# Attention tiles: the last two rounds of a tile stand in the next tile's first steps, three sum buffers, the turned maxima ahead of the first round

## The chip, the cores and the metric

The kernel runs on one core of one Trainium2 chip, as one program that works through four images one after the other. The metric is the device time of one execution in microseconds (us). Five engines work side by side, each with its own list of instructions: TensorE (PE in the profile, with PEld for its weight loads), VectorE (DVE), ScalarE (ACT), GpSimd (POOL) and SyncE (SP), which here only starts DMAs. They wait for one another by semaphores.

## The reference, cut to what matters

Two layers are computed. The change touches the attention of the first one only: 4 images, 4 heads of 32 channels, 4096 positions.

```python
# x: (4, 128, 64, 64); n = 64 * 64 = 4096, HEADS = 4, HD = 32
qkv = jnp.einsum('bhwc,oc->bohw', layernorm(x), qkv_w)
q, k, v = (t.reshape(b, HEADS, HD, n) for t in jnp.split(qkv, 3, axis=1))
scores = jnp.einsum('bhdn,bhdm->bhnm', q, k) / sqrt(HD)
attn = softmax(scores, axis=-1)
out = jnp.einsum('bhnm,bhdm->bhdn', attn, v)
x = x + jnp.einsum('bchw,oc->bohw', out.reshape(b, c, h, w), proj_w) + proj_b
# then: an MLP on x, and a second layer (3x3 conv, a small scan over 8 tokens, group norm)
```

## The kernel before

**Tiles.** In each image the attention is cut into NJ = 32 tiles: one head times 512 query positions. A tile `j` needs the scores of its 512 queries with all 4096 keys, and the work on it runs through UNITS = 16 steps `u`. A unit is 256 keys: two score matmuls (`scores`, L410 in the trace), each 128 keys by 512 queries, into one of two pairs of PSUM banks. ScalarE turns a unit into exponentials with one instruction over 128x1024 (L820) and puts it into one of NB = 8 buffers `p32`.

**Who runs ahead.** In step `u` TensorE first issues the scores of unit `u + 3` (LAG = 3; in steps 13 to 15 these are units 0 to 2 of the next tile). As there are only two pairs of banks, `scores` of unit `v` waits until the exponentials of unit `v - 2` are done (`s_p32`).

**Rounds.** The product with V goes in ROUNDS = 11 rounds (`pv_round`, L425 and L428). A round is three matmuls of 32 rows of output, one for each 128 keys, and one with `ones` that adds up the denominators, four in the four quarters of the array, all into bank OB; being f32, each appears twice in the trace. Rounds 2g and 2g+1 belong to group g of three units. The `ones` matmul reads `acc`, the sum of the group's three units, that GpSimd makes with two adds of 128x1024 (L1273, L1277; the sixth group, with one unit, has one half-size add, L1282). `acc` has two buffers; the first add of group g waits until the rounds of group g - 2 are done (`s_pv`). Before a tile's first round (R0) the bank OB must have been copied out by ScalarE: `copy_sums` (L838), which waits for the tile's last round (R10) and after which come a Ln (L830) and an Exp (L833) that make the reciprocal of the denominators. The three stand behind the exponentials of units 1, 4 and 6 of the next tile (`READ_SUMS`).

**Maxima.** Softmax needs the maximum over the keys for each query; it is taken two tiles ahead. For tile `j + 2` TensorE makes the scores once more, 32 matmuls (`max_tile`, L400), and VectorE reduces each to one column (L1041). They go through a ring of three PSUM banks (`RB3`) in a fixed order (`RING`): each entry waits until the entry three places ahead of it has been read (`s_red`). Four more entries of a tile stand in the same ring: `turn` (TensorE transposes the tile's 128x4 negated maxima, L437; VectorE splits them into two rows `chi` and `clo`, L1055 and L1057, that SyncE sends into `qst`) with the empty entry `none` behind it, `spread` (L442, VectorE L1064) and `project` (L449, VectorE L1073). VectorE begins a tile with `chunk_max` (L1046).

**What sets the order.** There is no scheduler: the order on TensorE is the order in which `attend` calls, step by step, what `step_order(u)` lists. Of the 32 maxima, steps 0 to 2 take one each, later steps mostly 3, 2, 2, and step 14 none. Rounds 0 to 7 stand at steps 3, 4, 6, 7, 9, 10, 12, 13, and the last three, R8, R9 and R10, all in step 15, each behind a maximum. `turn` stands at the end of step 1, `spread` in step 8, `project` in step 11. `heads` and `qchunks` run the tiles: some of them written out, the others as a loop for each head, whose end is behind step 15. The last two tiles of an image have no maxima to make.

Of the kernel before, what the change touches and what calls it, by code (L numbers as in the profile page):

```python
# [51 lines left out]
READ_SUMS = (1, 4, 6)  # L52
# [6 lines left out]
def step_order(u):  # L59

    counts = {"R": (3, 2, 2), "first": (1, 1, 1), "last": (3, 2, 0, 3)}
    n = counts["first"][u] if u < 3 else counts["last"][u - 12] if u >= 12 else counts["R"][u % 3]
    lo = sum(len([m for m in step_order(v) if not isinstance(m, str)]) for v in range(u))
    maxima = list(range(lo, lo + n))
    if u == UNITS - 1:
        return [maxima[0], "R8", maxima[1], "R9", maxima[2], "R10"]
    if u < 3 or u % 3 == 2:
        return maxima
    before = 2 if n == 3 else 1
    return maxima[:before] + [f"R{2 * (u // 3 - 1) + u % 3}"] + maxima[before:]  # L70


def ring_order():

    behind = {1: ["turn", "none"], 8: ["spread"], 11: ["project"]}
    return [what for u in range(UNITS) for what in
            [m for m in step_order(u) if not isinstance(m, str)] + behind.get(u, [])]
# [42 lines left out]
def build(nc, x_in, consts_in, raw_in, out, B):  # L120
# [7 lines left out]
    with ExitStack() as ctx:  # L128
# [33 lines left out]
        acc = take([2, 1024])  # L162
# [135 lines left out]
        def head_base(j):  # L298

            return (j & (NJ - NCH)) * TC  # L300
# [31 lines left out]
        def heads(eng, body):  # L332

            body(0, 0, True, True, True)
            for h in range(HEADS):
                lo, hi = max(h * NCH, 1), min((h + 1) * NCH, NJ - 2)
                with eng.Fori(0, hi - lo) as t:
                    body(t + lo, h, False, True, True)
            body(NJ - 2, HEADS - 1, False, True, False)
            body(NJ - 1, HEADS - 1, False, False, False)  # L340
# [3 lines left out]
        def _(pe):  # L344
# [27 lines left out]
            with pe.Fori(0, B) as b:  # L372
# [42 lines left out]
                def pv_round(j, h, r):  # L415
# [12 lines left out]
                    mm = nc.tensor.matmul(ps[96:128, OB, :], w("ones"), acc[:, g % 2, TC * (r % 2):TC * (r % 2) + TC],  # L428
# [35 lines left out]
                def attend(j, h, first, has_next, has_max):  # L464
                    J = b * NJ + j
                    real = ring_real(first, has_next, has_max)
                    for u in range(UNITS):
                        if u + LAG < UNITS:
                            scores(j, u + LAG, head_base(j))
                        elif has_next:  # L470
                            scores(j + 1, u + LAG - UNITS, head_base(j + 1))
                        for what in step_order(u):
# [979 lines left out]
```

## Time and profile before

| | us |
|---|---|
| three runs, median (lowest, highest) | 6572.1 (6569.3, 6582.3) |
| the profiled execution | 6574.7 |
| its span in the trace | 6572.9 |
| TensorE busy | 5901.9 (90%) |
| GpSimd busy | 4854.7 (74%) |
| VectorE busy | 4736.9 (72%) |
| ScalarE busy | 3535.5 (54%) |

Each image spends some 980 us in attention, where this change lies, and some 650 us in the rest. The views that matter are the busy times of a stretch, and the timeline, which lists what an engine did in order of time; "x2" in it is the number of like instructions merged in a row, and brackets give the idle time ahead of it and who ended that. The last matmul's end is modelled, so steps of TensorE are best read from start to start.

### The profile page before, as it was taken

The page shows a single profiled execution, that of the slowest core. Times are in us where ns is not written, and L with a number is a line of the kernel's source. Part 1 is how long each engine was busy: PE and PEld are TensorE (multiplying, and loading weights), DVE is VectorE, ACT ScalarE, POOL GpSimd, SP SyncE. Part 2 cuts the span into 40 slices and gives each one's busy share as a digit, 9 for nine tenths or more (in the row PEclk, how much of TensorE's full clock was granted, in tenths as well). Part 3 has the DMA queues.
Part 4 walks back from the last instruction along what each step waited for, and adds up shares of the span by engine and source line. Part 5 has one row for each costly group of instructions (what it writes and reads, how often), then busy time and mean ns, then how long its engine had stood idle before and what let it go on. Part 6 is the DMA issues. An engine that isn't in the chain of part 4 may idle for free. (4 is left out here: it accounts for less than half of the span.)

```text
span 6572.9 us, 109905 instructions
## 1 busy us (share of the span) xinstructions
PE 5901.9 (90%) x30544; PEld 2211.5 (34%) x30544; DVE 4736.9 (72%) x6592; ACT 3535.5 (54%) x4150; POOL 4854.7 (74%) x2377
## 2 busy tenths in 40 slices
PE   8999998787899999878799999987879999998786
PEld 2222222454322222245532222224543222222454
DVE  6777773787777777378677777737877777773786
ACT  4555555454465655545446565654544656565453
POOL 2888886698188888569818888857982888885798
PEclk8999999898799999989889999998988999999898
DMA  0000000000000000000000000000000000000000
GB/s 29 0 0 0 0 0 0 1 0 0 26 0 0 0 0 0 0 1 0 0 26 0 0 0 0 0 0 1 0 5 21 0 0 0 0 0 0 1 0 13
DMA packets 7118, 21.81 MB, mean 3 GB/s; under 512 B 2593, under 2 KB 2721, under 8 KB 6817
## 3 DMA queue, kind: packets, MB, share of 16 engines
q1 hardware_dynamic: 6944, 19.62, 0.8%
q8 instruction: 94, 1.54, 0.1%
q14 instruction: 80, 0.65, 0.0%
HBM read 10.96 MB, written 8.39 MB: 3 GB/s over the span
## 5 line engine op out<-in xcount | busy, mean ns | idle before, releaser
L1041 DVE TENSOR_REDUCE arena<-ps 128x1 f32<-128x512 f32 x4096 | 2655.4, 687 | 823.2 <-PE ps L400 794.8
L820 ACT ACTIVATE arena<-ps 128x1024 f32<-128x1024 f32 x2048 | 2044.7, 1024 | 1275.5 <-PE ps L410 1269.5
L1273 POOL TENSOR_TENSOR arena<-arena 128x1024 f32<-128x1024 f32 x640 | 1507.7, 2356 | 563.3 <-PE ps L428 354.9
L1277 POOL TENSOR_TENSOR arena<-arena 128x1024 f32<-128x1024 f32 x640 | 1509.1, 2358 | 98.0 <-ACT arena L820 57.2
L400 PE MATMUL ps<-arena 96*128 (+1 forms) x4096 | 1494.0, 396 | 31.3 <-DVE arena L1041 26.5
L425 PE MATMUL ps<-arena 128*32 128x512 f32 x8192 | 1492.7, 607 | 21.4 <-POOL arena L1277 20.3
L428 PE MATMUL ps<-arena,cst 128*32 128x512 f32 x2816 | 1475.0, 607 | 0.0
L410 PE MATMUL ps<-arena 98*128 (+1 forms) x4096 | 1218.5, 384 | 124.4 <-ACT arena L820 124.4
L1315 POOL TENSOR_TENSOR arena<-arena 128x1024 f32<-128x1024 f32 x448 | 848.3, 1915 | 196.7 <-DVE ps L1167 190.7
L400 PEld LDWEIGHTS ps<-arena 96*128 (+1 forms) x4096 | 396.4, 97 | 1550.6 <-DVE arena L1041 989.6
L921 ACT ACTIVATE ps<-ps 128x1024 f32<-128x1024 f32 x448 | 431.2, 1006 | 667.5 <-PE ps L622 667.2
L410 PEld LDWEIGHTS ps<-arena 98*128 (+1 forms) x4096 | 369.7, 98 | 764.0 <-issue 431.0
L1152 DVE TENSOR_TENSOR arena<-arena,ps 128x1024 f32<-128x1024 f32 x448 | 522.0, 1211 | 137.9 <-ACT arena L916 110.6
L1321 POOL TENSOR_TENSOR arena<-arena 128x1024 f32<-128x1024 f32 x224 | 528.4, 2359 | 15.4
L622 PE MATMUL ps<-negA,arena 32*128 32x512 f32 x1792 | 297.3, 737 | 251.3 <-DVE arena L1176 237.5
L1167 DVE TENSOR_TENSOR ps<-ps,arena 128x1024 f32<-128x1024 f32 x384 | 453.3, 1226 | 86.3 <-ACT ps L921 78.5
L655 PE MATMUL ps<-arena,cst 128*128 128x256 f32 (+2 forms) x1792 | 458.9, 403 | 22.7 <-POOL arena L1321 22.7
L1176 DVE TENSOR_TENSOR arena<-ps,arena 128x1024 f32<-128x1024 f32 x384 | 449.9, 1212 | 0.0
L425 PEld LDWEIGHTS ps<-arena 128*32 128x32 f32 x8192 | 214.0, 108 | 545.4 <-issue 499.1
L655 PEld LDWEIGHTS ps<-arena,cst 128*128 128x128 f32 x1792 | 311.8, 202 | 159.9 <-issue 110.3
L838 ACT ACTIVATE arena<-ps 128x512 f32<-128x512 f32 x128 | 76.4, 597 | 426.3 <-PE ps L428 426.3
L546 PE MATMUL ps<-x,cst 128*128 (+1 forms) x576 | 292.9, 659 | 4.1 <-DVE x L1133 4.1
(122 smaller groups left out, 4955.9 us busy)
## 6 DMA issues: line engine op xcount, KB each, us to landing
x<-x_in SPq DMA_DIRECT2D x16, 512.0 KB, 7.8
out<-arena SPq DMA_DIRECT2D x16, 512.0 KB, 7.4
arena<-arena SPq DMA_DIRECT2D x256, 1.0 KB
cst<-consts_in SPq DMA_DIRECT2D x1, 2320.5 KB, 9.0
arena<-raw_in SPq DMA_DIRECT2D x1, 192.0 KB, 9.0
```

Source lines behind the costliest of these rows:

```text
L400: nc.tensor.matmul(ps[:, bank, :], qst[0:96, ds(j * TC + m // NCH * 128, 128)], kst[0:96, ds(head + m % NCH * TC, TC)], start=True, stop=T ...
L410: mm = nc.tensor.matmul(ps[:, ST + 2 * (u % 2) + t, :], kst[0:98, ds(head + (2 * u + t) * 128, 128)], qst[0:98, ds(j * TC, TC)], start=Tru ...
L425: nc.tensor.matmul(ps[32 * t:32 * t + 32, OB, :], v_block(h, k), p32[:, k // 2 % NB, TC * (k % 2):TC * (k % 2) + TC], start=(r == 0), stop ...
L428: mm = nc.tensor.matmul(ps[96:128, OB, :], w("ones"), acc[:, g % 2, TC * (r % 2):TC * (r % 2) + TC], start=(r == 0), stop=tail)
L655: mm = nc.tensor.matmul(to.rearrange("p (s q e) -> p s q e", s=k, q=RB), w("ident"), of, start=False, stop=(n == FOLDED - 1 and ts != (2, ...
L820: nc.scalar.activation(p32[:, u % NB, :], src, ACT.Exp, scale=SCALE).then_inc(s_p32, 1)
L1041: nc.vector.tensor_reduce(mx[:, m:m + 1], ps[:, bank, :], AX.X, ALU.max).then_inc(s_red, 1)
L1152: nc.vector.tensor_tensor(rows_n_e(states(t, par, pair)), over_n(us[:, par, :], t, pair), over_e(ps[:, BB, :], t, pair), ALU.mult).then_in ...
L1273: nc.gpsimd.tensor_tensor(acc[:, g % 2, :], p32[:, u % NB, :], p32[:, (u + 1) % NB, :], ALU.add).then_inc(s_pair, 1)
L1277: nc.gpsimd.tensor_tensor(acc[:, g % 2, :], acc[:, g % 2, :], p32[:, (u + 2) % NB, :], ALU.add).then_inc(s_acc, 1)
L1315: nc.gpsimd.tensor_tensor(of, of, over_e(csb[:, par, :], t, pair), ALU.mult).then_inc(s_hc, 1)
L1321: nc.gpsimd.tensor_tensor(half[:, :, 0, :], half[:, :, 0, :], half[:, :, 1, :], ALU.add).then_inc(s_fold, 1)
```

## The change

- The rounds R9 and R10 of a tile move out of step 15 into steps 0 and 1 of the next tile (`ROUND_AT`); R8 stays in step 15, R0 to R7 where they were. The tile's loop now ends behind step 1 of the next tile, and tile 29 of an image is written out as well, since its successor has no maxima.
- `MAXIMA` sets how many maxima a step has: nearly always two, three in steps 2 and 14, one in steps 11 and 15. Within a step the round stands behind the first maximum.
- `turn` and `none` go from the end of step 1 to step 3, just ahead of R0.
- `acc` gets three buffers; the first add of group g waits for the rounds of group g - 3, and that of the last group for R5 (before: R7).
- ScalarE's `copy_sums`, Ln and Exp stand behind the exponentials of units 4, 6 and 8 (before: 1, 4, 6).

No instruction that computes is added or removed.

```diff
 TILES = 4 * NCH
 GROUPS_J = 6
 ROUNDS = 11
-READ_SUMS = (1, 4, 6)
+ACCS = 3
+READ_SUMS = (4, 6, 8)
...
-def step_order(u):
-
-    counts = {"R": (3, 2, 2), "first": (1, 1, 1), "last": (3, 2, 0, 3)}
-    n = counts["first"][u] if u < 3 else counts["last"][u - 12] if u >= 12 else counts["R"][u % 3]
-    lo = sum(len([m for m in step_order(v) if not isinstance(m, str)]) for v in range(u))
-    maxima = list(range(lo, lo + n))
-    if u == UNITS - 1:
-        return [maxima[0], "R8", maxima[1], "R9", maxima[2], "R10"]
-    if u < 3 or u % 3 == 2:
-        return maxima
-    before = 2 if n == 3 else 1
-    return maxima[:before] + [f"R{2 * (u // 3 - 1) + u % 3}"] + maxima[before:]
+MAXIMA = (2, 2, 3, 2, 2, 2, 2, 2, 2, 2, 2, 1, 2, 2, 3, 1)
+ROUND_AT = {min(3 * (r // 2) + 3 + r % 2, UNITS + 1): r for r in range(ROUNDS)}
+
+
+def maxima_of(u):
+
+    lo = sum(MAXIMA[:u])
+    return list(range(lo, lo + MAXIMA[u]))
 
 
 def ring_order():
 
-    behind = {1: ["turn", "none"], 8: ["spread"], 11: ["project"]}
-    return [what for u in range(UNITS) for what in
-            [m for m in step_order(u) if not isinstance(m, str)] + behind.get(u, [])]
+    behind = {8: ["spread"], 11: ["project"]}
+    ahead = {3: ["turn", "none"]}
+    return [what for u in range(UNITS) for what in ahead.get(u, []) + maxima_of(u) + behind.get(u, [])]
 
 
 RING = ring_order()
...
-        acc = take([2, 1024])
+        acc = take([ACCS, 1024])
...
         def heads(eng, body):
 
-            body(0, 0, True, True, True)
+            body(0, 0, (True, True, True), (False, True, True))
             for h in range(HEADS):
-                lo, hi = max(h * NCH, 1), min((h + 1) * NCH, NJ - 2)
+                lo, hi = max(h * NCH, 1), min((h + 1) * NCH, NJ - 3)
                 with eng.Fori(0, hi - lo) as t:
-                    body(t + lo, h, False, True, True)
-            body(NJ - 2, HEADS - 1, False, True, False)
-            body(NJ - 1, HEADS - 1, False, False, False)
+                    body(t + lo, h, (False, True, True), (False, True, True))
+            body(NJ - 3, HEADS - 1, (False, True, True), (False, True, False))
+            body(NJ - 2, HEADS - 1, (False, True, False), (False, False, False))
+            body(NJ - 1, HEADS - 1, (False, False, False), None)
...
-                    mm = nc.tensor.matmul(ps[96:128, OB, :], w("ones"), acc[:, g % 2, TC * (r % 2):TC * (r % 2) + TC],
+                    mm = nc.tensor.matmul(ps[96:128, OB, :], w("ones"), acc[:, g % ACCS, TC * (r % 2):TC * (r % 2) + TC],
...
                 for u in range(LAG):
                     scores(0, u, 0)
 
-                def attend(j, h, first, has_next, has_max):
+                def step(j, u, flags, late=None):
+
+                    first, has_next, has_max = flags
                     J = b * NJ + j
                     real = ring_real(first, has_next, has_max)
-                    for u in range(UNITS):
-                        if u + LAG < UNITS:
-                            scores(j, u + LAG, head_base(j))
-                        elif has_next:
-                            scores(j + 1, u + LAG - UNITS, head_base(j + 1))
-                        for what in step_order(u):
-                            if isinstance(what, str):
-                                pv_round(j, h, int(what[1:]))
-                            elif has_max:
-                                max_tile(j + 2, what, head_base(j + 2), *in_ring(b, j, what, real))
-                        if u == 1 and has_next:
-                            turn_max(J + 1, *in_ring(b, j, "turn", real))
-                        if u == 8 and not first:
-                            spread_sums(J - 1, *in_ring(b, j, "spread", real))
-                        if u == 11 and not first:
-                            out_project(J - 1, *in_ring(b, j, "project", real))
+                    if u + LAG < UNITS:
+                        scores(j, u + LAG, head_base(j))
+                    elif has_next:
+                        scores(j + 1, u + LAG - UNITS, head_base(j + 1))
+                    if u == 3 and has_next:
+                        turn_max(J + 1, *in_ring(b, j, "turn", real))
+                    if u == 3:
+                        pv_round(*late)
+                        late = None
+                    for n, m in enumerate(maxima_of(u)):
+                        if has_max:
+                            max_tile(j + 2, m, head_base(j + 2), *in_ring(b, j, m, real))
+                        if n == 0 and late is not None:
+                            pv_round(*late)
+                    if u == 8 and not first:
+                        spread_sums(J - 1, *in_ring(b, j, "spread", real))
+                    if u == 11 and not first:
+                        out_project(J - 1, *in_ring(b, j, "project", real))
+
+                def attend(j, h, flags, behind):
+
+                    for u in range(2, UNITS):
+                        step(j, u, flags, (j, h, ROUND_AT[u]) if u in ROUND_AT else None)
+                    for u in range(2):
+                        late = (j, h, ROUND_AT[UNITS + u])
+                        if behind is None:
+                            pv_round(*late)
+                        else:
+                            step(j + 1, u, behind, late)
+                for u in range(2):
+                    step(0, u, (True, True, True))
                 heads(pe, attend)
                 tail = b * RING_IMAGE + RING_FIRST + NJ * len(RING)
                 spread_sums(b * NJ + NJ - 1, RB3[0], tail + 1)
@@ -1094,11 +1109,11 @@
                         chunk_max(J + 1, RING_START + b * RING_IMAGE + RING_FIRST + j * len(RING))
                         dve.wait_ge(s_cneg, J + 2)
                     for u in range(UNITS):
-                        for m in step_order(u):
-                            if has_max and not isinstance(m, str):
+                        if u == 3 and has_next:
+                            max_rows(J + 1, bank("turn"))
+                        for m in maxima_of(u):
+                            if has_max:
                                 reduce_tile(j + 2, m, bank(m))
-                        if u == 1 and has_next:
-                            max_rows(J + 1, bank("turn"))
                         if u == 8 and not first:
                             scale_sums(J - 1, bank("spread"))
                         if u == 11 and not first:
@@ -1268,18 +1283,18 @@
                     for g in range(GROUPS_J - 1):
                         u = 3 * g
                         pool.wait_ge(s_p32, J * UNITS + u + 2)
-                        pool.wait_ge(s_pv, J * GROUPS_J + g + 5)
+                        pool.wait_ge(s_pv, J * GROUPS_J + g + GROUPS_J - ACCS + 1)
                         pool.sem_inc(s_seen, 1)
-                        nc.gpsimd.tensor_tensor(acc[:, g % 2, :], p32[:, u % NB, :], p32[:, (u + 1) % NB, :],
+                        nc.gpsimd.tensor_tensor(acc[:, g % ACCS, :], p32[:, u % NB, :], p32[:, (u + 1) % NB, :],
                                                 ALU.add).then_inc(s_pair, 1)
                         pool.wait_ge(s_p32, J * UNITS + u + 3)
                         pool.wait_ge(s_pair, J * (GROUPS_J - 1) + g + 1)
-                        nc.gpsimd.tensor_tensor(acc[:, g % 2, :], acc[:, g % 2, :], p32[:, (u + 2) % NB, :],
+                        nc.gpsimd.tensor_tensor(acc[:, g % ACCS, :], acc[:, g % ACCS, :], p32[:, (u + 2) % NB, :],
                                                 ALU.add).then_inc(s_acc, 1)
                     pool.wait_ge(s_p32, (J + 1) * UNITS)
-                    pool.wait_ge(s_pv, J * GROUPS_J + GROUPS_J + 4)
+                    pool.wait_ge(s_pv, J * GROUPS_J + 2 * GROUPS_J - ACCS)
                     pool.sem_inc(s_seen, 1)
-                    nc.gpsimd.tensor_tensor(acc[:, 1, 0:TC], p32[:, (UNITS - 1) % NB, 0:TC],
+                    nc.gpsimd.tensor_tensor(acc[:, (GROUPS_J - 1) % ACCS, 0:TC], p32[:, (UNITS - 1) % NB, 0:TC],
                                             p32[:, (UNITS - 1) % NB, TC:2 * TC], ALU.add).then_inc(s_acc, 1)
                 qchunks(pool, attend)
                 weights(NJ - 1, b * NJ + NJ - 1)

```

How the order of instructions moves on TensorE at a tile's end: before, R8 to R10 in step 15, and then the loop's end. L400 is a maximum, L425 and L428 a round, L410 a pair of scores.

```order
L400 MATMUL ps<-arena 128x512 [waits s_red]
L425 MATMUL ps<-arena 32x512 x3
L428 MATMUL ps<-arena,cst 32x512
L399 REGISTER_ALU
L400 MATMUL ps<-arena 128x512 [waits s_red]
L422 REGISTER_ALU
L425 MATMUL ps<-arena 32x512 [waits s_acc]
L425 MATMUL ps<-arena 32x512
L428 MATMUL ps<-arena,cst 32x512
L337 REGISTER_ALU
L337 COMPARE_AND_BRANCH
```

Now, in the same place of the loop (L398 is a maximum, L423 and L426 a round), the end of the next tile's step 1: a maximum, R10, a maximum, and the loop's end.

```order
L398 ISA [waits s_red]
L398 MATMUL ps<-arena 128x512
L420 REGISTER_ALU
L423 MATMUL ps<-arena 32x512 [waits s_acc]
L423 MATMUL ps<-arena 32x512
L426 MATMUL ps<-arena,cst 32x512
L397 REGISTER_ALU
L398 ISA [waits s_red]
L398 MATMUL ps<-arena 128x512
L334 REGISTER_ALU
L334 COMPARE_AND_BRANCH
```

R8 and R9 no longer stand close ahead of R10, and the branch follows a maximum instead of a round.

On ScalarE, at a tile's beginning, before: the copy of bank OB (L838) stands behind the exponentials of unit 1 (L820 is an exponential).

```order
L820 ACTIVATE arena<-ps 128x1024 [waits s_pv]
L836 REGISTER_ALU
L838 ACTIVATE arena<-ps 128x512 [waits s_on,s_pv]
L817 REGISTER_ALU
L820 ACTIVATE arena<-ps 128x1024 [waits s_pv,s_st]
```

Now it (L853) stands behind those of unit 4 (L835 is an exponential).

```order
L835 ACTIVATE arena<-ps 128x1024 [waits s_pv,s_st]
L832 REGISTER_ALU
L833 REGISTER_ALU [waits s_st]
L835 ACTIVATE arena<-ps 128x1024 [waits s_pv]
L851 REGISTER_ALU
L853 ACTIVATE arena<-ps 128x512 [waits s_on,s_pv]
```

The three exponentials of units 2 to 4 that stood behind the copy now stand ahead of it.

On TensorE in step 3, now: the turned maxima (L435) between the scores and R0; before, L437 stood between a maximum and the scores of step 2.

```order
L408 MATMUL ps<-arena 128x512
L433 REGISTER_ALU
L434 REGISTER_ALU [waits s_cneg]
L435 MATMUL ps<-cst,arena 4x128 [waits s_red]
L418 REGISTER_ALU
L420 ISA [waits s_oev]
L423 MATMUL ps<-arena 32x512 [waits s_acc]
```

R0 stands directly behind the turn, and the step's two maxima behind R0.

## Rows read from the trace of the kernel before

**Rows 1.** Busy time by stretch: us, then each engine; attention of the second image.

```profile
1760.00:2750.00 990.00, 943.66 (x4949) 249.67 (x4949) 711.67 (x1158) 573.04 (x618) 798.71 (x385) 0.98 0.00 0
```

**Rows 2.** Timeline of ScalarE, the copies of bank OB: start us, us, instruction, idle before.

```profile
592.15 0.60 ACT L838 ACTIVATE arena<-ps 128x512 f32<-128x512 f32 x1 [3.19 <-PE ps L428]
...
622.13 0.60 ACT L838 ACTIVATE arena<-ps 128x512 f32<-128x512 f32 x1 [3.19 <-PE ps L428]
622.62 2.90 ACT L820 ACTIVATE arena<-ps 128x1024 f32<-128x1024 f32 x3
```

**Rows 3.** Timeline of TensorE, steps 0 to 2 of a tile.

```profile
622.00 0.61 PE L410 MATMUL ps<-arena 98*128 x2
622.45 0.38 PE L400 MATMUL ps<-arena 96*128 x1
623.78 0.60 PE L410 MATMUL ps<-arena 98*128 x2 [0.95 <-ACT arena L820]
...
624.44 0.27 PE L437 MATMUL ps<-cst,arena 128*4 128x128 f32 x1
624.69 0.60 PE L410 MATMUL ps<-arena 98*128 x2
625.47 0.39 PE L400 MATMUL ps<-arena 96*128 x1 [0.17 <-DVE arena L1041]
```

**Rows 4.** Timeline of TensorE, steps 4 and 5, and step 8, of the same tile.

```profile
627.87 0.60 PE L410 MATMUL ps<-arena 98*128 x2
...
629.84 0.60 PE L410 MATMUL ps<-arena 98*128 x2
630.28 0.60 PE L400 MATMUL ps<-arena 96*128 x2
630.71 0.60 PE L410 MATMUL ps<-arena 98*128 x2
...
634.96 0.60 PE L410 MATMUL ps<-arena 98*128 x2
...
636.95 0.61 PE L410 MATMUL ps<-arena 98*128 x2
```

**Rows 5.** Timeline of TensorE, step 11 of the tile before, with its project.

```profile
611.14 0.60 PE L410 MATMUL ps<-arena 98*128 x2
...
613.05 0.60 PE L410 MATMUL ps<-arena 98*128 x2
```

**Rows 6.** Timeline of VectorE, from step 1 on: maxima, chi, clo, maxima.

```profile
624.63 0.69 DVE L1041 TENSOR_REDUCE arena<-ps 128x1 f32<-128x512 f32 x1 [1.08 <-PE ps L400]
625.24 0.27 DVE L1055 TENSOR_SCALAR arena<-ps 4x128 f16<-4x128 f32 x1
625.55 0.28 DVE L1057 SCALAR_TENSOR_TENSOR arena<-ps,arena 4x128 f16<-4x128 f32 x1
626.05 3.36 DVE L1041 TENSOR_REDUCE arena<-ps 128x1 f32<-128x512 f32 x5 [0.23 <-PE ps L400]
630.04 4.49 DVE L1041 TENSOR_REDUCE arena<-ps 128x1 f32<-128x512 f32 x7 [0.63 <-PE ps L400]
```

**Rows 7.** Timeline of GpSimd, first groups of a tile.

```profile
620.97 2.35 POOL L1273 TENSOR_TENSOR arena<-arena 128x1024 f32<-128x1024 f32 x1 [2.22 <-PE ps L428]
...
626.11 2.37 POOL L1273 TENSOR_TENSOR arena<-arena 128x1024 f32<-128x1024 f32 x1
...
630.88 2.36 POOL L1273 TENSOR_TENSOR arena<-arena 128x1024 f32<-128x1024 f32 x1
```

**Rows 8.** Timeline of ScalarE, the copies that end the last two tiles of image two.

```profile
2706.32 0.60 ACT L838 ACTIVATE arena<-ps 128x512 f32<-128x512 f32 x1 [3.31 <-PE ps L428]
...
2732.30 0.60 ACT L838 ACTIVATE arena<-ps 128x512 f32<-128x512 f32 x1 [6.84 <-PE ps L428]
```

**Rows 9.** Queues' packets, MB, share: 1820 to 2080 us, then the whole span.

```profile
q8 instruction: 2, 0.03, 0.1%
...
q8 instruction: 94, 1.54, 0.1%
```

## Prediction

> **What bounds the kernel now.** The busy times of a stretch come first: in the attention of one image TensorE is busy 943.66 of 990 us, at a mean granted clock of 0.98 of full speed (the 2.4 GHz level), while VectorE has 712, ScalarE 573 and GpSimd 799 [rows 1]. So TensorE's list of instructions sets the time here, and only its idle moments and the cost of switching can be had. The reader should then see the period: the copy of bank OB comes once for each tile, at 592.15 and 622.13, so a tile takes 29.98 us [rows 2]; I use 29.97, which most of the others show. That repeats through the image but for its last tiles.
>
> Next comes the timeline of TensorE over one tile, read from start to start. Steps without a wait give unit prices. Step 5 (scores, two maxima) lasts 630.71 - 629.84 = 0.87: 0.44 for the scores and 0.43 for two maxima, so 0.22 for a maximum [rows 4]. Step 4 has the same and a round: 1.97, so a round costs 1.10 [rows 4]. Step 8 with `spread` takes 1.99 [rows 4], so 1.12 for it; step 11 with `project` takes 1.91 [rows 5], so 1.04. The turn takes 0.25 [rows 3]. A tile has 16 score pairs, 32 maxima (two for each step on average) and 11 rounds: 16 x 0.87 + 11 x 1.10 + 1.12 + 1.04 + 0.25 = 28.43 us. The tile lasts 29.97; 1.54 are waits.
>
> Two of the waits are plain at the tile's beginning. Step 0 has scores and one maximum, 0.66 of work, and lasts 623.78 - 622.00 = 1.78: 1.12 lost, and the trace names ScalarE's exponentials [rows 3]. On ScalarE one sees why: it sat idle for 3.19 us ahead of the copy, which waits for R10, and then had to do the copy and three exponentials one after the other (2.90 us for the three) [rows 2]; the scores of unit 4 need the exponentials of unit 2. The second: the maximum at 625.47 comes 0.78 behind the start of the scores at 624.69, which take 0.44, so 0.34 lost [rows 3]. It waited for the reduction that began at 624.63 [rows 6], 0.84 earlier. That 0.84, from the start of a reduction to the next use of its bank, is the price of VectorE's ring that I use below. The rest, 1.54 - 1.12 - 0.34 = 0.08, is small change in the steps with two maxima ahead of a round.
>
> **The change part by part.** No computing instruction goes, so 28.43 stays the floor; the rounds are as isolated between 128-column matmuls as they were (before, a maximum stood between R8, R9 and R10), so 1.10 holds for each.
>
> *The bubble of step 0* (1.12) goes if ScalarE no longer blocks. Now the exponentials of units 2, 3 and 4 stand ahead of the copy and need only their scores. Behind the copy are queued the exponentials of unit 5 and later. Counted from the start of step 1: scores 0.44, a maximum 0.22, R10 until 1.76, the copy 0.60 [rows 2], so done near 2.5. R0 asks for it after step 1 (1.97), step 2 (1.1 and more), scores and turn (0.69): 3.8. There is 1.3 us of cover. The scores of unit 5 are issued only at 1.97, so the copy delays the exponentials of unit 5 hardly, and scores of unit 7, which need them, come at 5.7.
>
> *The sums.* GpSimd waited 2.22 us for R9 at the tile's beginning [rows 7]. A group costs it 630.88 - 626.11 = 4.77 [rows 7], and TensorE takes one for each three steps, 4.8 to 5.9 us. In all it is busy 798.71 / 32 = 25.0 us in a tile [rows 1], some 25.3 with the gaps between its adds. With two buffers and R9 in the next tile's step 0 the first sum of the next tile would come still later; with three it waits only for R7, in step 13, so that the unit-1 exponentials release it some 7 us ahead of R0. The two adds take 4.8. I count nothing for it, neither gain nor loss; if that cover of 2 us were gone, R0 would wait for the rest.
>
> *The ring of maxima.* Two steps now have three maxima, 14 and 2, each behind a maximum that ends the step ahead. From the start of that last maximum (0.00) its reduction starts 0.41 later (the maximum just ahead of the turn began 0.22 before 624.44 [rows 3], at 624.22, and its reduction at 624.63 [rows 6]), so its bank is free at 0.41 + 0.84 = 1.25. TensorE reaches the third maximum of the next step, which wants that bank, at 0.22 + 0.44 + 0.44 = 1.10. It waits 0.15 to 0.17, in both steps: 0.33 for a tile.
>
> *The turn.* Its bank is the one freed by the first of step 2's three maxima, and it comes right when that is free. Its two VectorE instructions stand behind the reductions of step 2. On the same scale (last maximum of step 1 at 0.00): reductions, 0.64 apart when they queue (seven in 4.49 [rows 6]), start at 0.41, 1.07, 1.71 and 2.35; chi 0.61 behind, at 2.96, clo at 3.27, done at 3.55, with the intervals of rows 6. TensorE: three maxima until 1.48, scores, turn at 1.92, R0, the first maximum behind R0 at 3.27, the second at 3.49. The second wants the turn's bank. How long clo's end takes to free it is not visible: at the earliest at once (0.06 lost), at the latest when VectorE itself goes on, 626.05 less 625.83, and a little more for TensorE (0.30 later, 0.36 lost) [rows 6]. I take 0.25, near the upper row, since VectorE frees the bank by an instruction of its own after waiting for clo. The turn's work no longer stands where the maxima of step 2 waited for it (0.34, gone).
>
> *The loop's branch* on TensorE stood behind R10, 1.10 us of queued work, and stands behind a single maximum of 0.22. It shows no idle time before: the scores at 622.00 follow R10. The bound is zero if the sequencer is ahead across R10, and 0.25 if it is not (nearest row: the 0.23 that VectorE takes to step through a wait, an increment and a wait [rows 6]). I take zero, because R10 is still just one maximum further back.
>
> *The moves past other queues.* Behind R9 and R10 in the new place are the scores of units 4 and 5. Exponentials of unit 4 need R9 (they overwrite its buffer) and those of unit 7 need R10; both are issued ahead of those scores, so nobody new waits. SyncE's two small DMAs start some 3 us later, but the scores that need them stand in step 13. The reciprocals come two exponentials later, still ahead of `spread` in step 8 by about 3 us.
>
> **The sum.** New tile: 28.43 + 0.33 + 0.25 = 29.01, so 0.96 less than 29.97. For tiles 1 to 29: 29 x 0.96 = 27.8. Tile 0 has no rounds in its steps 0 and 1, but four more maxima there (0.9 later), and leaves R9 and R10 to tile 1 (2.2 earlier): +1.3. The last two tiles, without maxima, take 25.98 [rows 8], against GpSimd's own 25.3: with three buffers they near that, +1.3. One image gains 30.4, four 122. The profiled execution took 6574.7, which gives 6453, and as the median of the runs is 2.6 lower, **6450 us**.
>
> **Rivals.** *The branch shows.* If TensorE stands 0.25 to 0.5 us at each end of a tile for the branch and the longer setup of the next addresses, some 120 times: +30 to +60, so 6480 to 6510. For it: the cover shrinks from 1.1 to 0.22. Against it: no branch of this program shows an idle time that the views name.
>
> *The waits of the ring are smaller*, because VectorE, with a calmer list, frees banks earlier than its rows say: both 0.33 and 0.25 halve, 0.29 x 120 = 35 less, 6415.
>
> *A new wait takes the place of the old one.* GpSimd or the copy of OB holds R0 by about what was won: 6550 to 6580. Against it: covers of 2 and 1.3 us, twice what the terms are unsure by.
>
> *Slower: the loop no longer stays on chip.* The trace shows two instruction packets of 16 KB in 260 us, about nine tiles, so the loop is not fetched again in each turn; 94 of them take 0.1% of 16 engines' span, 1.1 us each [rows 9]. The new loop is 211 listed instructions against 205. If that, or where it now begins, made each turn fetch two blocks ahead of the branch's target, it would cost about 2.2 us in each of 112 turns (28 an image), 246 in all, against 122 gained: 6696. It turns the sign from 1.1 us for a turn, one block. The Trainium skill (Runtime: NRT & Kernel Launch, "Instruction fetch mechanics") says that a taken branch to a target outside the fetched window forces such a fetch; by that rule the lengths decide, and the trace of before agrees only in that its loop fits.
>
> The Trainium skill (Advanced Engine Details and Errata, "Control Flow Timing") gives 51 ns for a branch and 108 for one with a compare; by that the branch rival would be worth at most 0.16 us, an estimate from that page, some 19 us in all. No row here shows it.
>
> **How the numbers follow.** As worked out 0.66, branch shows 0.12, ring freer 0.08, new wait 0.07, slower 0.07. The main case alone has an uncertainty of 0.15 us for the turn and 0.05 for each ring wait, 30 us in all either way, 6420 to 6480. The range takes in the freer ring and most of the branch: **6415 to 6505**. A measurement of this kernel can tell about 0.2%, 13 us, from no change. Faster by more: 0.66 + 0.12 + 0.08 and a third of the new wait, 0.88. Same: 0.05. Slower: 0.07.
>
> **What would show it.** The copies of OB 29.0 us apart, and ScalarE idle for less than 1 us ahead of them; no idle time of TensorE behind the scores of step 0; waits of 0.15 for the third maximum of steps 14 and 2; 0.1 to 0.35 ahead of the last maximum of step 3; GpSimd waiting for exponentials, not for rounds. I am wrong if R0 shows a wait for GpSimd or for the copy, if an idle time stands at each loop end, or if the number of instruction packets rises to one or more for a tile.

## The result and the profile after

| | before | changed |
|---|---|---|
| median (lowest, highest), us | 6574.2 (6569.3, 6582.3) | 6415.3 (6408.4, 6417.9) |
| profiled execution, its span, us | 6574.7, 6572.9 | 6414.8, 6413.0 |
| ratio to before, 95% interval | | 0.9758 (0.9743 to 0.9772) |
| copy to copy of bank OB in a tile, us | 29.97 | 28.72 |

The forecast was 6450, in a range from 6415 to 6505. The direction and the mechanism held; the gain is 159 us where 122 were forecast, so the time lies on the lower edge of the range. That it is inside, by 0.3 us, is luck: two of the four runs are below 6415. Most of this part is about the missing 37.

Busy time by stretch, as in [rows 1]; the attention of the second image in the changed kernel.

```profile
1720.00:2690.00 970.00, 948.45 (x4971) 255.77 (x4970) 717.23 (x1167) 600.18 (x637) 807.56 (x392) 0.98 0.00 0
```

TensorE is busy for 948 of 970 us, at the same granted clock of 0.98; it was 944 of 990. This stretch reaches farther into the next stage, hence the few more instructions. From the image's first scores to its last round both kernels have the same numbers of instructions on every engine (4892 matmuls on TensorE), in 915 us where it was 954.

The timeline of ScalarE, the copies of OB of two tiles that follow each other, as in [rows 2].

```profile
577.01 0.60 ACT L853 ACTIVATE arena<-ps 128x512 f32<-128x512 f32 x1
...
605.73 0.60 ACT L853 ACTIVATE arena<-ps 128x512 f32<-128x512 f32 x1
```

The period is 28.72, and the idle time ahead of the copy, 3.19 in [rows 2], is gone. The timeline of TensorE, from step 14 to the start of step 4, answers to [rows 3] (L398 is a maximum, L408 a pair of scores, L423 a round, L435 the turn).

```profile
598.97 0.60 PE L408 MATMUL ps<-arena 98*128 x2
...
600.15 0.60 PE L408 MATMUL ps<-arena 98*128 x2
...
601.89 0.61 PE L408 MATMUL ps<-arena 98*128 x2
...
603.87 0.60 PE L408 MATMUL ps<-arena 98*128 x2
...
605.83 0.60 PE L408 MATMUL ps<-arena 98*128 x2
606.27 0.99 PE L398 MATMUL ps<-arena 96*128 x3
607.23 0.60 PE L408 MATMUL ps<-arena 98*128 x2
607.66 0.27 PE L435 MATMUL ps<-cst,arena 128*4 128x128 f32 x1
607.87 0.63 PE L423 MATMUL ps<-arena 128*32 128x512 f32 x3
...
608.87 0.82 PE L398 MATMUL ps<-arena 96*128 x2
609.57 0.60 PE L408 MATMUL ps<-arena 98*128 x2
```

Read from start to start: steps 0 and 1 take 1.98 and 1.96, just the price of a step with a round, so the bubble of 1.12 is closed. Step 2 takes 1.40 where 1.10 is work, step 14 takes 1.18 where 1.10 is work, and the two maxima behind R0 take 0.70 - 0.44 = 0.26 more than two in a row do.

For steps 2 and 3 this tile is not a typical one. In tiles 1 to 28 of the four images, 112 in all, step 2 takes 1.39 to 1.41 in four and 1.26 to 1.30 in the others. The tile ahead of the one shown is one of those others, in the same timeline:

```profile
577.11 0.60 PE L408 MATMUL ps<-arena 98*128 x2
...
578.39 0.60 PE L408 MATMUL ps<-arena 98*128 x2
...
580.04 0.39 PE L398 MATMUL ps<-arena 96*128 x1
580.59 0.38 PE L398 MATMUL ps<-arena 96*128 x1 [0.16 <-DVEq L1075]
580.82 0.60 PE L408 MATMUL ps<-arena 98*128 x2
```

Here step 2 takes 1.28, so it loses 0.18, and the two maxima behind R0 take 0.78, so they lose 0.34. The two losses make up for each other: 0.52 here, 0.56 in the tile above.

TensorE's timeline at step 11, from its project to its end, answering to [rows 5]:

```profile
622.94 1.02 PE L447 MATMUL ps<-arena 96*128 96x512 f32 x2
623.79 0.60 PE L408 MATMUL ps<-arena 98*128 x2
```

Project takes 0.85 here; it took 1.04 before. The timelines of VectorE around steps 2 and 3, answering to [rows 6], and of GpSimd, answering to [rows 7]:

```profile
606.03 2.54 DVE L1056 TENSOR_REDUCE arena<-ps 128x1 f32<-128x512 f32 x4 [0.62 <-PE ps L398]
```

```profile
600.97 2.37 POOL L1288 TENSOR_TENSOR arena<-arena 128x1024 f32<-128x1024 f32 x1 [1.26 <-ACT arena L835]
603.42 2.36 POOL L1292 TENSOR_TENSOR arena<-arena 128x1024 f32<-128x1024 f32 x1
```

GpSimd's first sum now waits for exponentials instead of R9 and ends at 605.78, 2.09 ahead of R0 at 607.87. ScalarE's timeline at the end of an image, the copies that end its last two tiles, answering to [rows 8], and the queue of instruction packets over the whole span, answering to [rows 9]:

```profile
2628.71 0.60 ACT L853 ACTIVATE arena<-ps 128x512 f32<-128x512 f32 x1
...
2654.13 0.60 ACT L853 ACTIVATE arena<-ps 128x512 f32<-128x512 f32 x1 [8.40 <-PE ps L426]
```

```profile
q8 instruction: 102, 1.67, 0.1%
```

The last two copies are 25.42 apart where it was 25.98; the copy ahead of the last one has another place in its tile now, so this is not yet a tile's own time. The instruction queue has eight packets more in the whole span; none comes with each tile.

### The profile page after: what moved, and what is told of

It is laid out like the page before. It is cut to its first block and busy times, and to the rows that moved or that the text cites. A ratio compares the mean times of both kernels' runs of the same rounds, so it can differ in the third digit from the quotient of the medians.

```text
span 6413.0 us, 110365 instructions
## 1 busy us (share of the span) xinstructions
PE 5871.5 (92%) x30544; PEld 2224.7 (35%) x30544; DVE 4732.2 (74%) x6592; ACT 3594.5 (56%) x4150; POOL 4863.4 (76%) x2377
## 5 line engine op out<-in xcount | busy, mean ns | idle before, releaser
L835 ACT ACTIVATE arena<-ps 128x1024 f32<-128x1024 f32 x2048 | 2092.9, 1024 | 1447.2 <-PE ps L408 1414.7
L398 PE MATMUL ps<-arena 96*128 (+1 forms) x4096 | 1529.7, 396 | 30.0 <-DVEq L1075 17.3
L423 PE MATMUL ps<-arena 128*32 128x512 f32 x8192 | 1493.5, 606 | 31.0 <-POOL arena L1292 30.6
L426 PE MATMUL ps<-arena,cst 128*32 128x512 f32 x2816 | 1475.8, 607 | 0.0
L408 PE MATMUL ps<-arena 98*128 (+1 forms) x4096 | 1232.6, 383 | 1.9 <-ACT arena L835 1.4
L398 PEld LDWEIGHTS ps<-arena 96*128 (+1 forms) x4096 | 396.1, 97 | 1582.3 <-DVE arena L1056 632.2
L408 PEld LDWEIGHTS ps<-arena 98*128 (+1 forms) x4096 | 374.9, 98 | 560.0 <-issue 304.9
L423 PEld LDWEIGHTS ps<-arena 128*32 128x32 f32 x8192 | 213.0, 108 | 578.7 <-issue 524.0
L1253 POOL TENSOR_SCALAR arena<-arena,cst 128x512 f32<-128x512 f32 x32 | 24.6, 768 | 291.3 <-DVE arena L1015 291.3
```

What stands on the lines that cost most here:

```text
L398: nc.tensor.matmul(ps[:, bank, :], qst[0:96, ds(j * TC + m // NCH * 128, 128)], kst[0:96, ds(head + m % NCH * TC, TC)], start=True, stop=T ...
L408: mm = nc.tensor.matmul(ps[:, ST + 2 * (u % 2) + t, :], kst[0:98, ds(head + (2 * u + t) * 128, 128)], qst[0:98, ds(j * TC, TC)], start=Tru ...
L423: nc.tensor.matmul(ps[32 * t:32 * t + 32, OB, :], v_block(h, k), p32[:, k // 2 % NB, TC * (k % 2):TC * (k % 2) + TC], start=(r == 0), stop ...
L835: nc.scalar.activation(p32[:, u % NB, :], src, ACT.Exp, scale=SCALE).then_inc(s_p32, 1)
```

## The experiments

Each kernel was timed beside the kernel before; medians here are compared with one of 6574 to 6576. "A tile" is the distance from copy to copy, 28.72 us in the changed kernel.

### The copy's place alone: e1_copy_late

On the kernel before:

```diff
-READ_SUMS = (1, 4, 6)
+READ_SUMS = (4, 6, 8)
```

> The kernel before with one part of the change alone: the copy of bank OB, the Ln and the Exp stand behind the exponentials of units 4, 6 and 8; rounds, maxima, turn and the two sum buffers as before. My theory, that the 1.12 us lost in step 0 come from the copy's place on ScalarE alone: the wait goes, a wait of 0.25 us of R0 for GpSimd's first group comes in its place, a tile takes 29.1 us and the kernel about 6470. Rival, that the late rounds are needed for it, since the copy has to wait for R10 in either place: a tile stays near 29.9 and the kernel at 6560 or more.

Measured: 6472.4 us, ratio 0.985 (0.9835 to 0.9865), 29.13 us for a tile. So one line, which moves the copy with its Ln and Exp, brings 102 of the 159 us, and the bubble of step 0 came from ScalarE's order alone. TensorE's timeline, steps 0 to 3 (L437 is the turn here):

```profile
494.86 0.60 PE L410 MATMUL ps<-arena 98*128 x2
...
495.52 0.59 PE L410 MATMUL ps<-arena 98*128 x2
...
496.66 0.60 PE L410 MATMUL ps<-arena 98*128 x2 [0.22 <-ACT arena L820]
497.20 0.39 PE L400 MATMUL ps<-arena 96*128 x1
497.58 0.60 PE L410 MATMUL ps<-arena 98*128 x2
498.02 0.60 PE L400 MATMUL ps<-arena 96*128 x2
498.67 0.63 PE L425 MATMUL ps<-arena 128*32 128x512 f32 x3
```

Step 0 takes 0.66. In place of the 1.12 come smaller waits: 0.22 for an exponential ahead of step 2, 0.10 and 0.16 around its maximum, and 0.12 ahead of R0, which GpSimd's first group holds. The expectation had only the last, at 0.25, and kept the old ring wait of 0.34.

### Two sum buffers in the changed kernel: e2_two_sums

```diff
-ACCS = 3
+ACCS = 2
```

> The changed kernel with two sum buffers in place of three. My theory: the first sum of a tile then waits for R9, which stands in step 0 of that tile, and starts some 2.8 us later than now; its 4.9 us end about 0.75 us behind the time at which R0 comes now, so R0 waits that long in each tile: 29.45 us for a tile, about 6505. Rival, that the third buffer is worth nothing: 28.72 and 6415.

Measured: 6508.0 us, ratio 0.9898 (0.9883 to 0.9913), 29.38 us for a tile. As expected: R0 now stands behind GpSimd, in TensorE's timeline:

```profile
499.76 0.27 PE L435 MATMUL ps<-cst,arena 128*4 128x128 f32 x1
500.97 0.63 PE L423 MATMUL ps<-arena 128*32 128x512 f32 x3 [0.94 <-POOL arena L1292]
```

R0 comes 1.21 behind the turn where it was 0.21; of these 1.00, about 0.34 is time that the changed kernel loses behind R0 in any case, so 0.66 is what the tile loses. With two buffers the new order as a whole (rounds, maxima and turn) is 36 us slower than e1_copy_late.

### The third maxima to steps with a round: e3_even_maxima

```diff
-MAXIMA = (2, 2, 3, 2, 2, 2, 2, 2, 2, 2, 2, 1, 2, 2, 3, 1)
+MAXIMA = (2, 2, 2, 2, 2, 2, 3, 2, 2, 2, 2, 1, 3, 2, 2, 1)
```

> The changed kernel with the third maximum of steps 2 and 14 moved to steps 6 and 12, which have a round and are followed by a step with a round. My theory, that TensorE's waits are those of the three banks where three maxima stand with no round between: step 2's (0.30) and step 14's (0.08) go, and with the shorter queue on VectorE also the 0.26 behind the turn: 0.64 us less for a tile, 28.1 us, about 6340. Rival, that VectorE's sum of work sets the pace and the waits only move: 28.6 us or more, 6400 to 6415.

Measured: 6346.1 us, ratio 0.9658 (0.9643 to 0.9673), 28.20 us for a tile. That confirms the ring: 69 us below the changed kernel with the same work. TensorE's timeline, steps 2 and 3:

```profile
596.25 0.60 PE L408 MATMUL ps<-arena 98*128 x2
...
597.12 0.60 PE L408 MATMUL ps<-arena 98*128 x2
...
598.76 0.72 PE L398 MATMUL ps<-arena 96*128 x2
599.32 0.60 PE L408 MATMUL ps<-arena 98*128 x2
```

Step 2 lasts 0.87, without a wait. Behind the turn a wait of 0.12 is left (599.32 - 598.76 = 0.56 for two maxima that take 0.44): that is why the tile takes 28.20 and not 28.1.

### Two maxima ahead of project again: e4_step11_two

```diff
-MAXIMA = (2, 2, 3, 2, 2, 2, 2, 2, 2, 2, 2, 1, 2, 2, 3, 1)
+MAXIMA = (2, 2, 3, 2, 2, 2, 2, 2, 2, 2, 2, 2, 2, 2, 2, 1)
```

> The changed kernel with two maxima in step 11 (as the kernel before had) and two instead of three in step 14. Theory, that project costs 0.19 us more behind two maxima, since it then waits for a bank of the ring with its weight load: +0.19 there and -0.08 in step 14, +13 us, about 6428. Rival, that project is cheaper now for another reason, such as when VectorE hands over its input: only step 14's -0.08 is left, 6406.

Measured: 6422.3 us, ratio 0.9771 (0.9758 to 0.9784), 28.80 us for a tile. The total alone lies between both theories and its interval overlaps the changed kernel's, but TensorE's timeline at step 11 separates them:

```profile
508.78 0.39 PE L398 MATMUL ps<-arena 96*128 x1
509.01 0.60 PE L408 MATMUL ps<-arena 98*128 x2
...
509.95 1.12 PE L447 MATMUL ps<-arena 96*128 96x512 f32 x2
510.92 0.60 PE L408 MATMUL ps<-arena 98*128 x2
```

Step 11 lasts 1.91 again, as before the change, so project costs 1.04 behind two maxima and 0.85 behind one. It needs the bank of the maximum at 508.78, whose reduction starts 0.42 later; project starts 1.17 behind that maximum. Step 14, with two maxima, is down to 0.87. Behind a single maximum it needs an older bank and starts 0.22 behind the maximum ahead of it.

### The turn back in step 1: e5_turn_step1

```diff
-                    if u == 3 and has_next:
-                        turn_max(J + 1, *in_ring(b, j, "turn", real))
                     if u == 3:
...
+                    if u == 1 and has_next:
+                        turn_max(J + 1, *in_ring(b, j, "turn", real))
```

The ring's order and VectorE's order have the same move.

> The changed kernel with the turned maxima back at the end of step 1, all else as changed. My theory: two maxima of step 2 then wait for a bank (0.35 for the last maximum of step 1, 0.34 for the turn), in place of 0.30 now, the 0.26 behind R0 goes, and the 0.09 between a 128-column matmul and R0, which the turn hides, comes back: some 0.25 us more for a tile, 28.97 us, about 6445. Rival, that the turn's place is worth nothing: 6415.

Measured: 6461.4 us, ratio 0.982 (0.9804 to 0.9837), 29.01 to 29.06 us for most tiles and 29.10 to 29.15 for a stretch of them. The place of the turn is worth 46 us, more than the 30 expected. TensorE's timeline, steps 1 and 2:

```profile
613.84 0.39 PE L398 MATMUL ps<-arena 96*128 x1
...
615.42 0.97 PE L398 MATMUL ps<-arena 96*128 x3 [0.65 <-DVE arena L1056]
```

The maximum at 615.42 uses the bank of the one at 613.84, whose reduction ran from 614.26; by the 0.84 of the prediction it should come at 615.10. It came 0.32 later. The trace's records of TensorE's own queue say what those 0.32 are. This maximum is the first one of the loop's body, and four register instructions of its line stand behind the wait: the reduction ends at 614.95, they run from 614.99 to 615.37, and the weights are loaded at 615.39, 0.44 behind the reduction. It is so in all 112 tiles. In step 2 of the changed kernel one such instruction stands there and the load comes 0.13 behind the reduction; in step 14 none, and 0.05.

### The copy one unit earlier: e8_copy_unit3

```diff
-READ_SUMS = (4, 6, 8)
+READ_SUMS = (3, 6, 8)
```

> The changed kernel with the copy of bank OB behind the exponentials of unit 3 in place of 4. My theory: the exponentials of unit 4 then wait for R10 and end about 3.5 us behind the start of step 1; the scores of unit 6 at 3.3 us have to wait some 0.2 us, and more than that is hidden on GpSimd: 28.9 to 29.0 us for a tile, 6435 to 6450. Rival, that from some place on the copy is of no account: 6415.

Measured: 6422.9 us, ratio 0.9763 (0.9747 to 0.978), 28.72 us for a tile, the changed kernel's. The expected time missed, though the expected wait came. ScalarE's timeline, then TensorE's, steps 2 and 3:

```profile
604.03 0.60 ACT L853 ACTIVATE arena<-ps 128x512 f32<-128x512 f32 x1 [2.17 <-PE ps L426]
604.52 2.85 ACT L835 ACTIVATE arena<-ps 128x1024 f32<-128x1024 f32 x3
```

```profile
604.13 0.60 PE L408 MATMUL ps<-arena 98*128 x2
...
605.68 0.60 PE L408 MATMUL ps<-arena 98*128 x2
...
607.32 0.66 PE L398 MATMUL ps<-arena 96*128 x2
607.87 0.60 PE L408 MATMUL ps<-arena 98*128 x2
```

The exponentials of unit 4 are the first of the three and end at 605.54; the scores of unit 6 come at 605.68, 3.51 behind the start of step 1 at 602.17. So TensorE does wait for ScalarE: step 2 lasts 1.55 in nearly all tiles outside the first head, where the changed kernel has 1.26 to 1.30. But the two maxima behind R0 then take 0.55, and 0.51 in most tiles, where a typical tile of the changed kernel has 0.78. The turn's bank comes free on VectorE's time, and what TensorE loses ahead of it, it no longer waits for behind it.

### Finer orders of the maxima: e6_spread_one, e7_spread_turn, e9_turn_one

The line taken out is that of e3_even_maxima; those put in are e6_spread_one, e7_spread_turn and e9_turn_one, in this order.

```diff
-MAXIMA = (2, 2, 2, 2, 2, 2, 3, 2, 2, 2, 2, 1, 3, 2, 2, 1)
+MAXIMA = (2, 2, 2, 2, 2, 2, 3, 2, 1, 3, 2, 1, 3, 2, 2, 1)
+MAXIMA = (3, 2, 2, 1, 2, 2, 3, 2, 1, 3, 2, 1, 3, 2, 2, 1)
+MAXIMA = (2, 2, 2, 1, 2, 2, 3, 2, 2, 3, 2, 1, 3, 2, 2, 1)
```

> As e3_even_maxima, and step 8 with one maximum ahead of spread, step 9 with three. If spread, like project, costs about 0.19 us more behind two maxima because of the bank that it needs, a tile takes 28.0 us and the kernel some 6323. If only project has that, 28.2 us and 6346.

Measured: 6352.7 us, ratio 0.9658 (0.9642 to 0.9674), 28.20 us for a tile: spread has nothing to gain from a single maximum ahead of it. Of the two, only project has that.

> As e6_spread_one, and one of the two maxima behind R0 in step 3 moved to step 0. What is left of the wait for the turn's bank (0.11 in e3_even_maxima) then lies under the scores of step 4: 27.9 us for a tile, some 6310. If the wait only moves to step 0 or 4: no change from e6_spread_one.

Measured: 6355.9 us, ratio 0.9663 (0.9647 to 0.9679), 28.08 us for a tile in the first head and 28.14 to 28.27 in the others. The wait of the turn's bank went, and outside the first head others came in step 2: in TensorE's timeline its scores start at 623.61 and those of step 3 at 624.62, so it lasts 1.01 and not 0.87; in the first head it stays at 0.87. With four maxima in steps 0 and 1 in place of five (e9_turn_one, below) it is 0.87 in all tiles; why five do no harm in the first head is open.

> As e3_even_maxima, but step 3 keeps one maximum behind R0 and step 9 has three. The maximum that needs the turn's bank then stands behind the scores of step 4: of 28.20 us for a tile, 0.11 go, and with no step of three maxima ahead of one without a round nothing comes back: 28.09 us, some 13 us less than e3_again beside it. Rival, from e7_spread_turn, where the wait moved: same as e3_again.

> The kernel of e3_even_maxima once more, on the chip of e9_turn_one, so that the two can be compared: 6346 as before, 28.20 us for a tile.

Measured side by side: e9_turn_one 6339.6 us (6338.2 to 6344.4), ratio 0.964 (0.9627 to 0.9654), 28.08 us for a tile; e3_again 6356.5 us (6345.7 to 6360.1), ratio 0.9666 (0.9653 to 0.968), 28.20 us for a tile. The intervals of the two ratios just touch, but the distances of the copies tell them apart: the 0.12 for a tile are there, in the place where they were expected. This is the fastest kernel here, 76 us below the changed one. TensorE's timeline, steps 3 and 4, has no wait left:

```profile
625.45 0.39 PE L398 MATMUL ps<-arena 96*128 x1
625.67 0.60 PE L408 MATMUL ps<-arena 98*128 x2
626.11 0.38 PE L398 MATMUL ps<-arena 96*128 x1
```

### What are the late rounds for? e10_early_rounds and e11_early_sums3

On e1_copy_late, R8 to R10 stay in step 15:

```diff
-    counts = {"R": (3, 2, 2), "first": (1, 1, 1), "last": (3, 2, 0, 3)}
-    n = counts["first"][u] if u < 3 else counts["last"][u - 12] if u >= 12 else counts["R"][u % 3]
+    counts = {"R": (3, 2, 2), "first": (1, 1, 1), "last": (3, 2, 1, 3)}
+    n = counts["first"][u] if u < 3 else counts["last"][u - 12] if u >= 12 else 1 if u == 11 else counts["R"][u % 3]
...
-    before = 2 if n == 3 else 1
+    before = 1
```

> As e1_copy_late (the kernel before with the late copy; R8 to R10 in step 15, two sum buffers), and the maxima set so that each round has one maximum ahead of it, step 11 has one and step 14 one (before: none). It asks what the late rounds are needed for. If the 0.19 us of project and the 0.09 of the two maxima ahead of a round can be had without them: 28.85 us for a tile, about 6439, two fifths of the way from e1_copy_late to the changed kernel. If these terms hang on the late rounds: 6472.

Measured: 6462.5 us, ratio 0.9832 (0.9817 to 0.9847), 29.07 us for a tile. Project takes 0.85, and the 0.09 that step 6 lost with two maxima ahead of its round are gone (2.18 where it was 2.28), but the tile got shorter by only 0.06: R0 waits. TensorE's timeline, then GpSimd's:

```profile
610.88 0.38 PE L400 MATMUL ps<-arena 96*128 x1
611.52 0.63 PE L425 MATMUL ps<-arena 128*32 128x512 f32 x3 [0.26 <-POOL arena L1277]
```

```profile
609.12 2.35 POOL L1277 TENSOR_TENSOR arena<-arena 128x1024 f32<-128x1024 f32 x1
```

With two buffers there is a chain from R9 over GpSimd's two adds to R0, and it had become the limit. What TensorE saves elsewhere it then waits for here. So the last kernel gives the same order a third buffer, with the indices and waits of the change:

```diff
-                        pool.wait_ge(s_pv, J * GROUPS_J + g + 5)
+                        pool.wait_ge(s_pv, J * GROUPS_J + g + GROUPS_J - ACCS + 1)
...
-                    pool.wait_ge(s_pv, J * GROUPS_J + GROUPS_J + 4)
+                    pool.wait_ge(s_pv, J * GROUPS_J + 2 * GROUPS_J - ACCS)
```

> As e10_early_rounds, with three sum buffers: R8 to R10 still stand in step 15. In e10_early_rounds R0 comes 0.64 us behind the maximum ahead of it, where 0.31 is usual: it waits 0.33 for GpSimd's first sum, which waits for R9. With three buffers that sum waits for R7 and the 0.33 go: 28.74 us for a tile, about 6424, nearly the changed kernel's 28.72, and the late rounds would be worth nothing by themselves. Rival, that the late rounds are what frees R0: 29.07 us and 6462.

Measured: 6423.4 us, ratio 0.9773 (0.976 to 0.9787), 28.73 us for a tile and 28.65 in the first head. As expected. TensorE's timeline, the maximum and R0 (L426 here):

```profile
607.02 0.38 PE L401 MATMUL ps<-arena 96*128 x1
607.33 0.63 PE L426 MATMUL ps<-arena 128*32 128x512 f32 x3
```

R0 comes 0.31 behind the maximum, without a wait. So at the changed kernel's level the late rounds and the turn's new place add next to nothing to a late copy, three buffers and one maximum ahead of project and of each round: 28.73 against 28.72, and 8 us in the whole time, with intervals that overlap. Whether early rounds could also follow to the 28.08 of e9_turn_one was not tried; in their steps 0 to 2, which have no round, the waits of 0.22 and 0.16 of e1_copy_late are still there.

## Why the prediction was right, and where its sum was off

**What bounds the kernel.** Right: TensorE's list sets the tile. The rounds' and steps' unit prices of [rows 4] hold after the change within 0.02.

**The bubble of step 0** (1.12 gone). Right, and e1_copy_late shows it alone. The cover counted for the copy, 1.3 us ahead of R0, is there: it ends at 606.33, R0 comes at 607.87.

**The sums.** Right: a cover of 2.09 us where about 2 was worked out, and e2_two_sums shows that without the third buffer a tile takes 0.66 us more.

**The ring of maxima.** Two waits of 0.15 to 0.17 were forecast. Step 2 loses 0.16 to 0.20 in 108 of 112 tiles, as forecast. Step 14 loses 0.08, half of it. The forecast took the 0.84 from a reduction's start to the next use of its bank for both; that holds in step 2, where a register instruction stands between, while in step 14, without one, it is 0.75. Together 0.25 to 0.27 in place of 0.33. The step 2 of 1.40 shown above is one of four tiles in which the scores' weights come another 0.1 late behind the third maximum; why is open.

**The turn.** 0.25 was taken between 0.06 and 0.36. A typical tile has 0.34, so the upper row was the right one: the bank is free when VectorE goes on behind clo, as the idle time named by L1075 at 580.59 shows. In the tile shown first it is 0.26, since TensorE came later by 0.1.

**The floor of 28.43.** This is the step that failed: the sum of unit prices, with 1.10 for each round and 1.04 for project, and the sentence "so 28.43 stays the floor". Two of its prices were taken from steps of the kernel before in which they held a loss that the change removes.

- *Project*, 1.04. That had in it a wait for the bank of the ring, since two maxima stood ahead of it in step 11. The change leaves one, and project costs 0.85: 0.19 too much. The view of waits had a trace of it (the load of project waited for a reduction in 116 tiles, 47.7 us in all), and the prediction does not speak of it. That row alone could not decide: the load of spread has one like it (49.2 us in 116 tiles), and e6_spread_one shows nothing to gain there. e4_step11_two brings the 1.04 back.
- *The first round*, 1.10. A round behind a 128-column maximum starts 0.31 behind it, 0.09 more than the next matmul would. Behind the turn R0 starts 0.21 later, 607.87 - 607.66: with the turn at 0.25 and the switch of 0.09, 0.34 were counted, 0.13 too much.

The sum is then 28.43 - 0.19 - 0.13 = 28.11, and with the waits of a typical tile, 0.08, 0.18 and 0.34, it is 28.71, against 28.72 measured. The ring had 0.07 too much and the turn 0.09 too little, so these two errors nearly cancel, by luck, and the floor's 0.32 is what was missed. The kernel e9_turn_one, which has neither wait, takes 28.08: that is the floor as measured.

**The ends of an image.** From tile to tile the gain is 1.25 instead of 0.96, in the first head 1.18 (28.71 after 29.89). That makes 7 x 1.18 + 22 x 1.25 = 35.8 for an image. In all it is 159 / 4 = 39.8, so 4.0 for the first and last tiles, where 2.6 was forecast. Read from the scores of step 0, tile 0 brings 3.0 to 3.2 and not 1.3. The forecast took off 0.9 for four more maxima in its first steps, but tile 0 has 32 in either order, so only the 2.2 of the two rounds was to be counted; the rest is not traced. The last two tiles together, up to the last round, gain 1.3 to 1.5 in images one and four and nothing in images two and three (51.5 us in the second where it was 51.4), where 1.3 was forecast. 9.4 us an image were missed, 8.0 of them in the period.

**The rivals.** The branch at the loop's end shows no idle time: the scores at 605.83 stand 0.22 behind the maximum at 605.61. No new wait of R0, and no instruction fetched in each tile. The rival of a freer ring named nearly the right time, 6415, for a wrong reason: the waits of ring and turn were not smaller (0.60 together where 0.58 was counted), the floor was lower.

The forecast for the changed profile said that ScalarE would be idle for less than 1 us ahead of the copy (none), and put the distance of the copies at 29.0 (28.72). Both rows stand above.

## What to carry to other kernels

Where an engine takes its instructions in order, an evacuation that waits for the last result of a tile should stand behind all the work that others need sooner; moving the copy by three places, and its Ln and Exp by two, was worth 102 of 159 us here. A unit price read from a step is only a price if nothing in that step waits, hidden weight loads included: ask of each term whether the change removes something that the price contains. And when an order is made tighter, look for the next chain of dependences (here R9, two adds, R0) before counting the gain. Read a step in several tiles before taking it for the rule: a wait can move from one step to the next while the tile's time stays.

## What the runs showed of the hardware

- Three maxima in a step without a round cost 0.08 us of TensorE's time in step 14 and 0.16 to 0.20 in step 2 (0.30 in four of 112 tiles), with this ring of three banks; in steps 6, 9 and 12, with one maximum ahead of the round, a third one costs only its own 0.22. Spreading the same 32 maxima took the tile from 28.72 to 28.20, and to 28.08.
- Register instructions that stand behind a wait show in the time. The weight load that takes over a bank comes behind the end of its reduction by 0.05 us with none of them between (step 14 of the changed kernel), by 0.13 with one (step 2) and by 0.44 with four (e5_turn_step1), in 112 tiles each.
- A round directly behind the 128x4 transposition starts 0.20 to 0.21 us behind it, and 0.31 behind a 128-column maximum, which is 0.09 more than the 0.22 between two maxima.
